# The ninth transposed one-hot column of an edge group copied from PSUM by VectorE, at the head of its group, instead of by ScalarE

## The chip, the cores and the metric

The kernel runs on one core of a Trainium2 chip. Its time is the time of one execution on the device in microseconds (us). Before the change three runs gave 6067.23, 6084.72 and 6085.08 us; the median is 6084.72.

## The reference

The reference is a network of four layers on x, 128 blocks of 128 nodes with 128 features. What matters here is the second layer, whose edges make the work that the change touches; the third and fourth stand beside it in the same loop.

```python
x = x + _L0_gnn_ref(_layernorm(x), adj, ...)          # attention over each block of 128 nodes
x = x + _L0_ffn_ref(_layernorm(x), ..., edge_index)   # 524,288 edges, below
x = x + _L1_gnn_ref(_layernorm(x), adj, ...)          # 8-head attention and a feed-forward part
x = x + _L1_ffn_ref(_layernorm(x), ...)               # shared expert + top 2 of 8 experts

# in _L0_ffn_ref (HEADS = NUM_EXPERTS = 4)
h = (x_flat @ W_gat).reshape(M, HEADS, NUM_EXPERTS)
e = leaky_relu((h * att_src).sum(-1)[src] + (h * att_dst).sum(-1)[dst], negative_slope=0.2)
ee = jnp.exp(e - segment_max(e, dst)[dst])
alpha = ee / (segment_sum(ee, dst)[dst] + 1e-16)
agg = segment_sum(h[src] * alpha[:, :, None], dst).reshape(M, 16) + b_gat
scores = _layernorm(agg, ln_gamma, ln_beta).reshape(M, HEADS, NUM_EXPERTS).mean(1)
# softmax over the top 2 of the 4 scores weights four experts' GELU feed-forward outputs
```

## The kernel before

The first quarter of the time computes the first layer and the outputs of all four experts of the second, while VectorE sorts the edges by destination. Then comes one fused loop over 32 chunks of four blocks (`iteration(i, G, D, E, F, H)`, with `each_iteration` unrolling i = 0 to 3 and 32 to 35 and looping over 4 to 31). In iteration i the stages handle different chunks: G the edges of chunk i, D the second layer's gate and the third layer's scores of chunk i - 1, E its context and output of chunk i - 2, F its feed-forward part and the router of chunk i - 3, H the shared expert of chunk i - 4. Iteration 0 has G alone, iteration 1 G and D, iteration 2 also E, iteration 3 also F. Behind the loop the eight routed experts run tile by tile.

The sorted edges of a block of 128 destinations are cut into groups of 9 x 128 edges (`GT = 9`). There are 256 groups, two for each block: `first_group(q)` and one turn of the loop in `other_groups(q)`, for q = 0 to 3, so eight groups in an iteration. Between these calls each engine's program has the other stages' work, in an order written out by hand. Each engine runs its own program strictly in order and waits on semaphores; `Steps` only counts: `VG.at(g, "weights")` is the value that the semaphore has when VectorE has done the step "weights" of group g.

A group g takes these steps:

- GpSimd gathers 9 x 128 rows of the sources (L606), SyncE moves them into a ring of eight slots (L498).
- VectorE has made the one-hot matrix `Og` of the group's destinations, edges on the partitions, two groups ahead (L1585, `onehot_rows`).
- TensorE transposes its columns: the first eight (`transposed_rows`, L1031, into `OTp`) at the end of the group before, the ninth (L1052, into `OT8`, a piece of the PSUM bank p5) at the head of group g. Both pieces are copied by ScalarE to `words` in SBUF as bf16 (`copy`, L642, called in L770 and L771; 128x128 for the ninth, 128x1024 for the eight).
- TensorE adds the sums of the group before into PSUM (`sums_of`, L1045), waits for the ninth's copy and then does 27 small matmuls (L1059) that give every edge the score term of its destination, in `d8`, which lies in p5 too. Then it transposes the first eight columns of group g + 1 (L1031).
- VectorE waits for these 27 matmuls and computes the weights (L1641, L1642) and the weighted rows in three parts (L1644, L1646, L1647), then the one-hot matrix of group g + 2 (L1585).

VectorE's work between the groups, in its own order: behind `first_group(0)` the sums of the block (L1679), the choice of two experts and the gate's normalisation (L1697 to L1717) and a context (L1672, L1673); behind `other_groups(0)` the experts' outputs (L1732) and a normalisation (`stats`, ending in L1378); behind `other_groups(1)` a mask, a sum, a normalisation and the routing slots (to L1625); behind `first_group(2)` a maximum (L1667), another normalisation and a sum (L1760); behind `other_groups(2)` a sum, a normalisation and a maximum; behind `first_group(3)` a context and a maximum; behind `other_groups(3)` a context, a maximum and the router.

TensorE's work behind `first_group(1)`: the shared expert's first half (L1154, with four GELUs by ScalarE, L814), the feed-forward's second half (L1162, 32 matmuls), then the transposes of the normalised rows `xn` (L907), which ScalarE makes in L761 after its two DMA issues of L744 and L747. Behind `other_groups(0)` it has L1127, four matmul pairs of L1138 and a context (L1099); behind `first_group(0)`, `first_group(3)` and `other_groups(3)` a context of 16 matmuls (L1099) and transposes (L1094). ScalarE's exps of a whole score tile (L785) stand ahead of its part of `other_groups(2)`, `first_group(3)`, `other_groups(3)` and the next `first_group(0)`.

At the head of an iteration each engine loads five group bounds from SBUF into registers (L1632 on VectorE).

Of the kernel before, what the change touches and what calls it, by code (L numbers as in the profile page):

```python
# [14 lines left out]
P = 128  # L15
Q = 4
T = Q * P
GT = 9
# [64 lines left out]
def program(nc, a, NB, NE):  # L83
# [34 lines left out]
    with ExitStack() as ctx:  # L118
        def sb(name, shape, dt=F32):
            return ctx.enter_context(nc.sbuf_tensor(name, shape, dt))  # L120
# [4 lines left out]
        def sem(name):  # L125
            return ctx.enter_context(nc.semaphore(name))
# [62 lines left out]
        parts = sb("parts", [P, 2 * NB])  # L189
# [34 lines left out]
        OTf = words[:, :].bitcast(BF16)[:, 0:GT * P]  # L224
# [82 lines left out]
        OT8 = p5[:, P:P + P // 2].bitcast(BF16)  # L307
# [27 lines left out]
        passed = sem("passed")  # L335
# [50 lines left out]
        AE = Steps(sem("scalar_e"), [f"{s}{e}" for e in range(E0) for s in ("gelu0_", "gelu1_", "y")], first=0)  # L386


        VG = Steps(sem("vector_g"), ["weights", "parts", "onehot_after_next"])
        TG = Steps(sem("tensor_g"), ["T8", "sums_of_last", "dstscore", "next_T"])  # L390
        AG = Steps(sem("scalar_g"), ["T8", "next_T"])


        qs = range(Q)
# [240 lines left out]
        def _(act):  # L635
# [3 lines left out]
            def copy(steps, i, name, dst, src, *waits):  # L639
                for st, what in waits:  # L640
                    act.wait_ge(st.sem, st.at(i, what))
                act.activation(dst, src, ACT.Copy).then_inc(steps.sem, 1)  # L642
# [109 lines left out]
            act.wait_ge(TG.sem, TG.at(-1, "next_T"))  # L752
            act.activation(OTf[:, 0:8 * P], OTp, ACT.Copy).then_inc(AG.sem, AG.n)
            act.wait_ge(d_split, 1)
# [9 lines left out]
            def iteration(i, G, D, E, F, H):  # L764
# [2 lines left out]
                    starts_of = [act.value_load(gstart[0:1, bass.ds(i * Q + q, 1)], min_val=2 * q, max_val=2 * NP - 4) for q in range(Q + 1)]  # L767

                def group(g):
                    copy(AG, g, "T8", OTf[:, 8 * P:GT * P], OT8, (TG, "T8"))  # L770
                    copy(AG, g, "next_T", OTf[:, 0:8 * P], OTp, (TG, "next_T"))  # L771

                def first_group(q):
                    if G:
                        group(starts_of[q])

                def other_groups(q):
                    if G:
                        with act.Fori(starts_of[q] + 1, starts_of[q + 1]) as g:
                            group(g)  # L780
# [116 lines left out]
        def _(pe):  # L897
# [128 lines left out]
            def og(g):  # L1026
                return Og[:, bass.ds(g % OGS, 1), :, :].rearrange("p o k e -> p (o k) e")

            def transposed_rows(g):
                for k in range(8):  # L1030
                    m = pe.transpose(OTp[:, k * P:(k + 1) * P], og(g)[:, k, :], identb[:, :])  # L1031
                return m

            pe.wait_ge(VG.sem, VG.n)
            transposed_rows(0).then_inc(TG.sem, TG.n)

            def iteration(i, G, D, E, F, H):
# [4 lines left out]
                def sums_of(g, q):  # L1042
                    values = V3h[:, bass.ds(g % 2, 1), :, :, :]
                    for k in range(GT):
                        m = pe.matmul(sums[:, q * 3 * VW:(q + 1) * 3 * VW], og(g)[:, k, :],  # L1045
                                      values[:, :, :, k, :].rearrange("p o s f -> p (o s) f"), start=False, stop=False,
                                      skip_group_check=True)
                    return m

                def group(g, block, q, first=False):  # L1050
                    pe.wait_ge(VG.sem, VG.at(g - 1, "weights"))
                    pe.transpose(OT8, og(g)[:, 8, :], identb[:, :]).then_inc(TG.sem, 2 if first else 1)  # L1052
                    if not first:
                        pe.wait_ge(VG.sem, VG.at(g - 1, "parts"))
                        sums_of(g - 1, q).then_inc(TG.sem, 1)
                    pe.wait_ge(AG.sem, AG.at(g, "T8"))
                    for k in range(GT):
                        for part in range(3):
                            m = pe.matmul(d8[:, k * 8:(k + 1) * 8], OT[:, k, :],  # L1059
                                          dm3[:, bass.ds(block, 1), part, :].rearrange("p o f -> p (o f)"),  # L1060
                                          start=(part == 0), stop=(part == 2))
                    m.then_inc(TG.sem, 1)
                    pe.wait_ge(VG.sem, VG.at(g - 1, "onehot_after_next"))
                    transposed_rows(g + 1).then_inc(TG.sem, 1)

                def first_group(q):
                    if G:
                        group(starts_of[q], i * Q + q, (q - 1) % Q, first=isinstance(i, int) and i + q == 0)
                    elif D and q == 0:
                        last = pe.value_load(gstart[0:1, NB:NB + 1], min_val=2, max_val=2 * NP - 4)  # L1070
                        pe.wait_ge(VG.sem, VG.at(last - 1, "parts"))
                        sums_of(last - 1, Q - 1).then_inc(TG.sem, TG.n)

                def other_groups(q):
                    if G:
                        if q == 0 and D:
                            pe.wait_ge(VD.sem, VD.at(d, "agg"))
                        pe.matmul(sums[:, q * 3 * VW:(q + 1) * 3 * VW], onesb[:, :], zerob[:, 0:3 * VW], start=True, stop=False, skip_group_check=True)
                        with pe.Fori(starts_of[q] + 1, starts_of[q + 1]) as g:
                            group(g, i * Q + q, q)  # L1080
# [214 lines left out]
        def _(vec):  # L1295
# [8 lines left out]
            def do(chain, ins, bare=False):  # L1304

                chain.count(ins)
                chain.wait(vec)
                if bare:
                    vec.sem_inc(passed, 1)

            def sig(steps, i, name, ins, bare=False):
                ins.then_inc(steps.sem, 1)
                vec.wait_ge(steps.sem, steps.at(i, name))
                if bare:
                    vec.sem_inc(passed, 1)
# [267 lines left out]
            def onehot_rows(g):  # L1583
                dst = ring_dst[:, bass.ds(g % RING, 1), :].rearrange("p o k -> p (o k)").unsqueeze(2).broadcast_to([P, GT, P])
                return vec.scalar_tensor_tensor(Og[:, bass.ds(g % OGS, 1), :, :].rearrange("p o k e -> p (o k) e"),  # L1585
                                                dst, pair_base[:, bass.ds(g >> 1, 1)],
                                                iota[:, :].unsqueeze(1).broadcast_to([P, GT, P]), ALU.subtract, ALU.is_equal)
# [3 lines left out]
            vec.wait_ge(ring_filled, 2)  # L1591
            onehot_rows(1).then_inc(VG.sem, VG.n)
            vec.wait_ge(rows_out, 16)
# [33 lines left out]
            def iteration(i, G, D, E, F, H):  # L1627
# [6 lines left out]
                def group(g):  # L1634
                    cg.turn(g)
                    rows = ring[:, bass.ds(g % RING, 1), :, :].rearrange("p o k (h f) -> p (o k h) f", h=H0)
                    values = V3[:, bass.ds(g % 2, 1), :, :, :]
                    value = lambda s_: values[:, :, s_, :, :].rearrange("p o k (h f) -> p (o k h) f", h=H0)
                    high = lambda s_: V3h[:, bass.ds(g % 2, 1), s_, :, :].rearrange("p o k (h f) -> p (o k h) f", h=H0)
                    vec.wait_ge(TG.sem, TG.at(g, "dstscore"))  # L1640
                    sig(VG, g, "weights", vec.tensor_tensor(pairw[:, :, :], rows[:, :, 0:7:6], d8.rearrange("p (k o) -> p k o", o=2), ALU.mult))  # L1641
                    do(cg, vec.tensor_tensor(weight[:, :], pairw[:, :, 0], pairw[:, :, 1], ALU.max))  # L1642
                    vec.wait_ge(TG.sem, TG.at(g - 1, "sums_of_last"))
                    vec.tensor_tensor(value(0), rows[:, :, 1:6], weight[:, :].unsqueeze(2).broadcast_to([P, GT * H0, 1 + E0]), ALU.mult).then_inc(ring_freed, 1)  # L1644
                    vec.wait_ge(ring_freed, g + RING + 1)
                    do(cg, vec.tensor_tensor(value(1), value(0), high(0), ALU.subtract))  # L1646
                    vec.tensor_tensor(value(2), value(1), high(1), ALU.subtract).then_inc(VG.sem, 1)  # L1647
                    vec.wait_ge(ring_filled, g + 3)
                    onehot_rows(g + 2).then_inc(VG.sem, 1)
                    cg.end()  # L1650

                def first_group(q):
                    if G:
                        group(bounds[q])

                def other_groups(q):
                    if G:
                        vec.sem_inc(passed, 1)
                        with vec.Fori(bounds[q] + 1, bounds[q + 1]) as g:
                            group(g)  # L1660
# [236 lines left out]
```

## Time and profile before

| | |
|---|---|
| median of three runs | 6084.72 us |
| the profiled execution's own time | 6082.06 us |
| its span in the profile | 6080.3 us |
| TensorE busy | 4336.4 us (71%) |
| VectorE busy | 3572.8 us (59%) |
| GpSimd busy | 2880.7 us (47%) |
| ScalarE busy | 2464.3 us (41%) |
| ScalarE's copy of eight columns (L642) | 256 times, 1024 ns |
| VectorE's one-hot matrix (L1585) | 258 times, 1419 ns |

The profile is one execution. Busy time leaves out register, branch and semaphore instructions. In a timeline row the first number is the start in us from the start of the span, the second the length; consecutive instructions of one line are merged into a row with their count (x27). In brackets stands how long the engine was idle ahead of it and whose work ended that; "issue" means that the profile shows nothing it waited for. PE is TensorE's matmul, PEld its weight load, DVE VectorE, ACT ScalarE, POOL GpSimd, SP SyncE; an engine with a q is its queue. PEclk is the share of full clock that TensorE was granted, 1.0 being 2.4 GHz.

### The profile page before, as it was taken

The page shows a single profiled execution, that of the slowest core. Times are in us where ns is not written, and L with a number is a line of the kernel's source. Part 1 is how long each engine was busy: PE and PEld are TensorE (multiplying, and loading weights), DVE is VectorE, ACT ScalarE, POOL GpSimd, SP SyncE. Part 2 cuts the span into 40 slices and gives each one's busy share as a digit, 9 for nine tenths or more (in the row PEclk, how much of TensorE's full clock was granted, in tenths as well). Part 3 has the DMA queues.
Part 4 walks back from the last instruction along what each step waited for, and adds up shares of the span by engine and source line. Part 5 has one row for each costly group of instructions (what it writes and reads, how often), then busy time and mean ns, then how long its engine had stood idle before and what let it go on. Part 6 is the DMA issues. An engine that isn't in the chain of part 4 may idle for free.

```text
span 6080.3 us, 110284 instructions
## 1 busy us (share of the span) xinstructions
PE 4336.4 (71%) x28700; PEld 3095.7 (51%) x28701; DVE 3572.8 (59%) x10075; ACT 2464.3 (41%) x4956; POOL 2880.7 (47%) x2892
## 2 busy tenths in 40 slices
PE   2777687874267777777777777777777777729994
PEld 1555455553145555555555555555555555417773
DVE  8888888875346656655655665665665565512223
ACT  1545555552133433443443443443344343414441
POOL 0000000000777775666566566566566566765552
PEclk8888888877566767776776776776677677769997
DMA  3010000003222322222222222222222222234447
GB/s 104 35 35 28 34 28 34 28 33 69 35 37 34 43 34 29 38 31 29 38 32 29 38 31 29 35 34 29 29 38 32 29 37 55 81 97 142 140 139 219
DMA packets 462756, 315.31 MB, mean 52 GB/s; under 512 B 168766, under 2 KB 397422, under 8 KB 461950
## 3 DMA queue, kind: packets, MB, share of 16 engines
q0 software_dynamic: 91712, 67.57, 11.2%
q1 hardware_dynamic: 270126, 183.79, 10.6%
q10 hardware_dynamic: 100624, 60.96, 3.8%
q14 instruction: 223, 1.83, 0.1%
q8 instruction: 71, 1.16, 0.1%
HBM read 187.57 MB, written 95.43 MB: 47 GB/s over the span
## 4 chain that ended last, share of the span: by engine, by line
PE 38%; DVE 29%; issue 13%; ACT 9%; POOL 5%; DVEq 4%; DMA 2%; SPq 1%; ACTq 0%; POOLq 0%
PE pS L1087 4%; PE p L1289 4%; DVE spare L1330 4%; PE p L1099 4%; PE pS L931 3%; POOL xslot L615 3%; ACT big L785 2%; PE psG L1282 2%; PE pS L1282 2%; PE p L943 2%; PE p L1059 2%; DVE X L1732 2%; PE psG L1031 2%; POOL spare L606 2%; DVE nb_ L1361 1%
## 5 line engine op out<-in xcount | busy, mean ns | idle before, releaser
L606 POOL DMA_INDIRECT spare<-node_rows,gidx x2322 | 2329.2, 1003 | 1244.5 <-issue 669.8
L1330 DVE TENSOR_TENSOR spare<-spare 128x2048 f32<-128x2048 f32 (+1 forms) x442 | 749.0, 1744 | 34.4 <-ACT spare L650 27.4
L591 POOL PARTITION_ALL_REDUCE gmall<-gmx x1 | 2.3, 2312 | 1419.6 <-DVE gmx L1507 1419.6
L1059 PE MATMUL p<-dm,words 128*128 (+1 forms) x6912 | 242.7, 168 | 557.4 <-ACT words L642 553.8
L1059 PEld LDWEIGHTS p<-dm,words 128*128 128x128 bf16 x6912 | 215.2, 101 | 586.6 <-issue 350.9
L642 ACT ACTIVATE words<-psG 128x1024 bf16<-128x1024 bf16 x256 | 262.2, 1024 | 615.9 <-PE psG L1031 614.1
L1585 DVE SCALAR_TENSOR_TENSOR Og<-ring_dst,pair_base,iota 128x1152 bf16 (+1 forms) x258 | 366.1, 1419 | 143.4 <-SPq L501 104.5
L1641 DVE TENSOR_TENSOR pairw<-ring,p 128x72 f32<-128x72 f32 x256 | 59.8, 234 | 646.1 <-PE p L1059 379.9
L1099 PEld LDWEIGHTS p<-vext,spare 128*128 128x128 f32 x2048 | 398.2, 296 | 50.7 <-issue 43.7
L626 POOL DMA_INDIRECT yrows<-big,small x288 | 283.4, 984 | 271.2 <-DVE sm L1831 198.9
L1099 PE MATMUL p<-vext,spare 128*128 128x17 f32 x2048 | 401.1, 345 | 8.2 <-DVE bufC L1673 4.7
L642 ACT ACTIVATE spare<-p 128x512 f32<-128x512 f32 x256 | 149.5, 596 | 600.4 <-PE p L1094 598.2
L1667 DVE TENSOR_REDUCE nmax<-pS 128x8 f32<-128x1024 f32 x128 | 156.7, 1224 | 321.1 <-PE pS L1087 317.5
L785 ACT ACTIVATE big<-pS,nmax 128x128 f32<-128x128 f32 x1024 | 277.7, 383 | 144.9 <-DVE nmax L1667 144.9
L1031 PE MATMUL psG<-identb,Og 128*128 128x128 bf16 x2056 | 255.0, 278 | 86.8 <-DVE pairw L1641 43.8
L615 POOL DMA_INDIRECT xslot<-spare x256 | 258.6, 1010 | 111.3 <-issue 110.4
L1837 DVE TENSOR_TENSOR big<-p,small 128x512 f32<-128x512 f32 x72 | 49.8, 692 | 402.5 <-PE p L1289 402.5
L1045 PE MATMUL psG<-spare,Og 128*128 x2304 | 244.3, 202 | 55.7 <-DVE spare L1647 42.9
L931 PE MATMUL pS<-xTb,big 128*128 128x512 f32 x512 | 274.2, 663 | 0.0
L1289 PE MATMUL p<-spare,hid 128*128 128x128 f32 x2304 | 269.0, 275 | 0.0
L1289 PEld LDWEIGHTS p<-spare,hid 128*128 128x128 f32 x2304 | 262.9, 192 | 0.0
L943 PE MATMUL p<-big,hid 128*128 128x128 f32 x2048 | 262.7, 281 | 0.0
(411 smaller groups left out, 9446.0 us busy)
## 6 DMA issues: line engine op xcount, KB each, us to landing
spare<-in_m_W SPq DMA_DIRECT2D x148, 256.0 KB, 2.9
spare<-node_rows,gidx POOLq DMA_INDIRECT x2322
expert_rows<-yb SPq DMA_DIRECT2D x32, 1024.0 KB, 4.3
yb<-expert_rows ACTq DMA_DIRECT2D x32, 1024.0 KB
ring<-spare SPq DMA_DIRECT2D x258, 126.0 KB
ring<-xslot SPq DMA_DIRECT2D x74, 264.0 KB, 3.2
spare<-yrows SPq DMA_DIRECT2D x32, 512.0 KB, 8.8
spare<-xrows SPq DMA_DIRECT2D x32, 268.0 KB, 3.1
```

The costliest lines, as they stand in the source:

```text
L606: pool.indirect_dma_start(out=stage[:, h, 0, k, :], out_offset=None, in_=node_rows, in_offset=bass.IndirectOffsetOnAxis(ap=gidx[:, h, k:k ...
L615: pool.indirect_dma_start(out=xslot, out_offset=bass.IndirectOffsetOnAxis(ap=row[:, ROW + o:ROW + o + 1].bitcast(U32), axis=0), in_=row[:, ...
L642: act.activation(dst, src, ACT.Copy).then_inc(steps.sem, 1)
L785: m = act.activation(pexp[:, k, :], pS[:, k, :], ACT.Exp, bias=nmax[:, q, k:k + 1])
L931: pe.matmul(pS[:, 4 * f:4 * f + 4, :], w["f_W1"][:, e, f, :], xTb[:, :], start=True, stop=True).then_inc(TE.sem, 1)
L943: m = pe.matmul(p7[:, q * P:(q + 1) * P], hid[:, f, q * P:(q + 1) * P], w["f_W2"][:, e, f, :], start=False, stop=(f == 1), skip_group_chec ...
L1031: m = pe.transpose(OTp[:, k * P:(k + 1) * P], og(g)[:, k, :], identb[:, :])
L1059: m = pe.matmul(d8[:, k * 8:(k + 1) * 8], OT[:, k, :], dm3[:, bass.ds(block, 1), part, :].rearrange("p o f -> p (o f)"), start=(part == 0) ...
L1099: m = pe.matmul(ctxp[:, head * (HD + 1):(head + 1) * (HD + 1)], PTs[:, head, :], vext[:, q, head, :], start=True, stop=True)
L1289: m = pe.matmul(out[:, q * P:(q + 1) * P], hid1[:, f, q * P:(q + 1) * P], tile_W2[h][:, f, :], start=(f == 0 and q == 0), stop=(f == FC - ...
L1330: m = vec.tensor_tensor(y[o], x[0], x[1], op)
L1585: return vec.scalar_tensor_tensor(Og[:, bass.ds(g % OGS, 1), :, :].rearrange("p o k e -> p (o k) e"), dst, pair_base[:, bass.ds(g >> 1, 1) ...
```

## The change

ScalarE no longer copies the ninth transposed column. VectorE does, as the first instruction of its own part of group g, ahead of its wait for the score matmuls. The counts of steps follow: VectorE has four steps a group, ScalarE one. TensorE waits, ahead of the 27 matmuls of L1059, for ScalarE's copy of the first eight columns (which the wait for the ninth implied) and for VectorE's copy of the ninth.

```diff
-        VG = Steps(sem("vector_g"), ["weights", "parts", "onehot_after_next"])
+        VG = Steps(sem("vector_g"), ["T8", "weights", "parts", "onehot_after_next"])
         TG = Steps(sem("tensor_g"), ["T8", "sums_of_last", "dstscore", "next_T"])
-        AG = Steps(sem("scalar_g"), ["T8", "next_T"])
+        AG = Steps(sem("scalar_g"), ["next_T"])
...
                 def group(g):
-                    copy(AG, g, "T8", OTf[:, 8 * P:GT * P], OT8, (TG, "T8"))
                     copy(AG, g, "next_T", OTf[:, 0:8 * P], OTp, (TG, "next_T"))
...
                         sums_of(g - 1, q).then_inc(TG.sem, 1)
-                    pe.wait_ge(AG.sem, AG.at(g, "T8"))
+                    pe.wait_ge(AG.sem, AG.at(g - 1, "next_T"))
+                    pe.wait_ge(VG.sem, VG.at(g, "T8"))
                     for k in range(GT):
...
                     high = lambda s_: V3h[:, bass.ds(g % 2, 1), s_, :, :].rearrange("p o k (h f) -> p (o k h) f", h=H0)
+                    vec.wait_ge(TG.sem, TG.at(g, "T8"))
+                    vec.sem_inc(passed, 1)
+                    vec.tensor_copy(OTf[:, 8 * P:GT * P], OT8).then_inc(VG.sem, 1)
                     vec.wait_ge(TG.sem, TG.at(g, "dstscore"))
```

## Rows read from the trace of the kernel before

**Rows 1.** The page, part 4: the chain that ended last, by engine.

```profile
PE 38%; DVE 29%; issue 13%; ACT 9%; POOL 5%; DVEq 4%; DMA 2%; SPq 1%; ACTq 0%; POOLq 0%
```

**Rows 2.** The chain's longest pieces over the whole span: start us, us, what.

```profile
2039.99 3.59 PE p L1099 x16
...
5057.55 3.59 PE p L1099 x16
```

**Rows 3.** Waits, window 2039 to 5100: us in total, times, longest us.

```profile
PE p L1059 <- ACT words L642: 470.3, 158, 8.7
```

**Rows 4.** Timeline, TensorE, groups C0 to D1: start us, us, what [idle before <-releaser].

```profile
3038.80 1.03 PE L1059 MATMUL p<-dm,words 128*128 x27 [1.40 <-ACT words L642]
...
3049.58 0.83 PE L1059 MATMUL p<-dm,words 128*128 x27 [3.35 <-ACT words L642]
...
3068.06 1.08 PE L1059 MATMUL p<-dm,words 128*128 x27 [8.60 <-ACT words L642]
...
3082.67 0.88 PE L1059 MATMUL p<-dm,words 128*128 x27 [2.64 <-ACT words L642]
```

**Rows 5.** Source line L642: duration ns min/median/max, first and last start us.

```profile
L642 ACT ACTIVATE words<-p x256: 253/278/348, 1541.5 to 5171.0; 128x128 bf16<-128x128 bf16 x128
```

**Rows 6.** Timeline, VectorE, groups C0 to D1.

```profile
3038.71 0.19 DVE L1625 TENSOR_REDUCE meta<-spare 128x4 f32<-128x32 f32 x1
...
3040.05 0.23 DVE L1641 TENSOR_TENSOR pairw<-ring,p 128x72 f32<-128x72 f32 x1 [1.15 <-PE p L1059]
...
3053.95 0.69 DVE L1760 TENSOR_TENSOR X<-p,X 128x512 f32 x1 [0.23 <-DVE nbias L1378]
...
3064.15 1.22 DVE L1667 TENSOR_REDUCE nmax<-pS 128x8 f32<-128x1024 f32 x1
...
3078.71 1.22 DVE L1667 TENSOR_REDUCE nmax<-pS 128x8 f32<-128x1024 f32 x1 [4.67 <-PE pS L1087]
```

**Rows 7.** Timeline, TensorE, groups A0 to B1.

```profile
3098.21 1.08 PE L1059 MATMUL p<-dm,words 128*128 x27 [1.81 <-ACT words L642]
...
3108.32 0.88 PE L1059 MATMUL p<-dm,words 128*128 x27
...
3119.56 2.08 PE L1138 MATMUL p<-spare,a_W 128*128 128x512 f32 x2 [5.70 <-ACT dn L642]
...
3123.14 1.90 PE L1099 MATMUL p<-vext,spare 128*128 128x17 f32 x16
...
3125.56 1.03 PE L1059 MATMUL p<-dm,words 128*128 x27 [0.21 <-ACT words L642]
...
3132.58 3.84 PE L1162 MATMUL p<-a_W,spare 128*128 128x128 f32 x32
...
3137.40 0.66 PE L907 MATMUL p<-ident,xn 128*128 128x128 f32 x4 [0.98 <-ACT xn L761]
...
3139.10 0.66 PE L907 MATMUL pS<-ident,bufC 128*128 128x128 f32 x4 [0.39 <-DVE bufC L1673]
```

**Rows 8.** Timeline, VectorE, groups A0 to B0.

```profile
3101.78 0.23 DVE L1641 TENSOR_TENSOR pairw<-ring,p 128x72 f32<-128x72 f32 x1 [7.00 <-issue]
...
3119.17 0.29 DVE L1673 TENSOR_TENSOR bufC<-p,ones_zero 128x128 f32<-128x128 f32 x1
...
3134.13 0.20 DVE L1378 SCALAR_TENSOR_TENSOR nbias<-mv,rs 128x4 f32<-128x4 f32 x1
```

**Rows 9.** The chain, window 3090 to 3145: VectorE's queue loading a loop bound.

```profile
3101.21 0.19 DVEq L1632
```

**Rows 10.** Timeline, ScalarE, behind group B0.

```profile
3132.37 0.69 ACT L814 ACTIVATE hid<-pS,m_b 128x512 f32<-128x512 f32 x1 [0.17 <-PE pS L1154]
...
3135.70 1.65 ACT L761 ACTIVATE xn<-X,nbias,rs 128x128 f32 x4 [2.64 <-issue]
```

**Rows 11.** Windows: stretch, length, busy PE, PEld, DVE, ACT, POOL, then PEclk, DMA share, GB/s.

```profile
3026.00:3142.00 116.00, 87.33 (x643) 61.75 (x640) 68.46 (x237) 47.65 (x100) 71.99 (x72) 0.72 0.25 32
3068.00:3078.00 10.00, 9.94 (x61) 7.63 (x62) 3.39 (x8) 1.62 (x2) 7.72 (x8) 0.50 0.25 25
```

## The prediction

> **What bounds the kernel now.** I read the page first: its chain of work is spread, 38% TensorE, 29% VectorE, 13% issue [rows 1], so no one engine is the bound; the order of the waits is. The longest pieces of the chain [rows 2] show the structure: the same TensorE step (L1099) comes back from 2039.99 to 5057.55 in 26 periods, 116.06 us each. That is one iteration of the fused loop with all its stages, in which eight edge groups are handled. So the question is what the change does to one such period; whatever it is comes 28 times (iterations 4 to 31), and in part in iterations 1 to 3.
>
> Then the table of waits over these periods [rows 3]: TensorE's first score matmul (L1059) waits 470.3 us for ScalarE's copy into words. Divided by (5100 - 2039) / 116.06 = 26.4 periods this is 17.8 us a period. That is the wait the change takes away. Last the timelines of one period, engine by engine [rows 4 to 9], to see what stands at each of the eight groups in its place. I call the groups A0, A1 (first and other group of block 0), B0, B1, C0, C1, D0, D1. The period that I follow begins for groups C0 to D1 at 3038 and for the A0 to B1 behind them at 3098.
>
> **What the change does.** It removes 256 ScalarE copies of 278 ns [rows 5] and adds 256 VectorE copies. The matmuls of L1059 now wait for a VectorE instruction that stands at the head of VectorE's own group, so it runs only when VectorE has finished all that it does ahead of that group; TensorE is in order, so all behind L1059 on its queue waits too. Before, VectorE was needed only behind L1059. Nothing else moves: no DMA, no SP or POOL instruction; the ring of gathered rows only gets emptied later.
>
> The price of the copy (128x128 bf16 from PSUM) has no row. Nearest is VectorE's context product, 128x128 from PSUM in 0.29 [rows 8]; below it the 128x72 product of L1641, 0.23, above it the 512-column sum of L1760, 0.69 [rows 6]. I take 0.25, bounds 0.17 and 0.35. Then about 0.1 to TensorE and, at the other end, from the end of L1059 to L1641: 38.80 + 1.03 to 40.05, that is 0.22 [rows 4, 6]. L1059 itself is 0.83 to 1.08. So where VectorE comes to a group with TensorE standing, VectorE itself loses about 0.4 gap + 0.25 + 0.1 + 1.03 + 0.22 less the gap of about 0.5 that it has now: 1.5 us.
>
> The Trainium skill says (VectorE: DVE Perf Modes, section Specifications) that ScalarE lies nearer to PSUM than VectorE. The trace bears no price for that: 0.29 on VectorE against ScalarE's 0.278 for 128 columns [rows 8, 5]. Were the VectorE copy twice as long, five copies on the path of a period would make 1.3 us of it, 36 us in all.
>
> **Group by group.** Times are of the period shown.
>
> A0. VectorE, after its router work, comes round its loop and loads five loop bounds (L1632); the last such row ends at 3101.40 and L1641 starts at 3101.78, 7.00 behind VectorE's last busy instruction [rows 8, 9]. L1059 started at 3098.21, 1.81 behind a ScalarE wait [rows 7]. Now the copy is at about 3101.65, L1059 at 3102.0 (+3.8) and L1641 at 3103.4: VectorE +1.7. TensorE's 3.8 is not on the path, since the next thing it needs is VectorE at A1.
>
> A1. VectorE has a long run of selection and normalisation here and ends with L1673 at 3119.46 [rows 8]; TensorE did L1059 at 3108.32 [rows 7], under that cover. Now the copy is at 3119.46 + 1.7 + 0.4 = 3121.55 and L1059 at 3121.9, 13.6 late. VectorE: +1.5, now +3.2. TensorE: from L1059 at 3108.32 to the L1138 of 3119.56 are 11.24 us, of which 5.70 are idle [rows 7]; the 5.5 of work remain: that L1138 comes at 3127.4, L1099 ends near 3133. This is still ahead of VectorE at B0, so hidden.
>
> B0. This is the term that decides. VectorE adds the experts' outputs and normalises, ending at 3134.33 [rows 8], +3.2 = 3137.5. TensorE did L1059 at 3125.56 [rows 7]. Now the copy ends at 3138.0 and L1059 starts at 3138.1: 12.5 late. Behind it stand L1154, the four GELUs of ScalarE and L1162, all of which ran beside VectorE's normalisation. L1162 ends at 3132.58 + 3.84 = 3136.42 now [rows 7], so at 3148.9; the last GELU ends at 3133.06, so at 3145.6, and xn then needs the two DMA issues ahead of it (it starts 1.37 behind the norm at 3134.33 now) and its 1.65: 3148.6 [rows 8, 10]. The transposes of xn (L907, 3137.40) come at about 3148.9: +11.5. The 0.39 wait for VectorE's context at 3139.10 goes [rows 7]: +11.1. B1 then has VectorE waiting already, as now; all engines are 11.1 late.
>
> C0. TensorE waited 1.40 for ScalarE, to 3038.80 [rows 4]. VectorE ends its slot work at 3038.90 [rows 6], so the copy ends near 3039.4 and L1059 is at 3039.6: +0.8.
>
> C1. TensorE waited 3.35, for ScalarE's exp, to 3049.58 [rows 4]. VectorE has the maximum, a normalisation and L1760 ahead of it, to 3054.64 [rows 6]: L1059 at 3055.4 (+5.8), VectorE +1.5. The 5.8 is covered, as TensorE stood idle anyway before D0.
>
> D0. The 8.60 wait looks like the prize [rows 4]. But VectorE's path to it is no shorter: L1667 ends at 3065.37 [rows 6], +1.5 = 3066.9, the copy and L1059 follow at 3067.5 against 3068.06: 0.6 won, and that also takes back C1's 1.5.
>
> D1. VectorE ends L1667 at 3079.93 and has nothing more; L1059 can start at 3080.55 instead of 3082.67 [rows 4, 6]: 2.1 won.
>
> Sum of a period: +11.1 + 0.8 - 0.6 - 2.1 = **+9.2 us**. Of 17.8 us of waits that are removed, 2.7 are won, since VectorE is late in the others; and 11.1 are lost where there was no wait at all. 28 x 9.2 = 258. In iterations 1 to 3 stages are missing (the GELUs and L1162 behind B0 first of all): I put 10 us for them, from 0 to 25. The rest of the span is untouched. The profiled execution took 6082.06, 2.7 below the median of the three shown, 6084.72. 6082 + 258 + 10 = **6350 us**.
>
> **The clock, the largest unknown.** TensorE's granted clock is 0.50 (1.2 GHz of 2.4) through the ten us behind the wait at D0 and 0.72 over the period [rows 11]. L1099 takes 3.59 there and 1.90 at 3123.14 [rows 2, 7]. TensorE's idle time moves: about 3.5 instead of 8.60 before D0, half a us before D1, 10 us before L1059 of A1, 5 before B0. I take no change, and as bounds: L1099 at both D0 and D1 at the upper level, -3.4; L1162 at the lower, +3.8.
>
> **The rivals.**
> Warmer: with the gaps before D0 and D1 short, both L1099 run at 1.90. A period costs 5.8: 6082 + 162 + 10 = 6254. For it: the gap before D1 falls to half a us. Against: the clock stays at 0.50 through ten us of nearly unbroken work behind D0 [rows 11]. Chance 0.12.
> Colder: with the gap of 5 us before B0, L1162 runs at 1.2 GHz, 7.7 instead of 3.84. A period costs 13.0: 6082 + 364 + 10 = 6456. For it: after the idle time before D0 the clock is low. Against: L1138 before B0 follows a gap of 5.70 already. Chance 0.09. The Trainium skill (TensorE: Matmul & The Clock Gate, section on oscillation in real kernels) says that idle gaps between bursts put the array back to its lower clock, so each burst begins slow; the trace agrees at D0.
> Faster than before: TensorE's lateness at B0 does not reach the end, because the pipeline behind has slack, and only the won waits remain: 0.8 - 0.6 - 2.1 = -1.9 a period, 6082 - 53 = 6029. It decides from the point where the lateness at B0 costs under 1.9. For it: TensorE is busy only 87.33 of 116 us [rows 11]. Against: the idle places behind B0 are waits for VectorE and ScalarE, which the same L907 feeds. Chance 0.04.
> No effect: gathers or the ring pace the groups. Against: they get slower demand only. 6082, chance 0.02.
> The forecast has 0.73.
>
> **Numbers.** About 0.3% (18 us) is what a measurement of this kernel can tell from no change. The range 6240 to 6440 takes in the warmer case, half the way to the bound of the colder one, the copy's bounds (five copies x 0.1 x 28 = 14) and the early iterations; outside lie the colder, faster and no-effect cases, some 0.15, and some of the forecast's own tail. Slower 0.95, same 0.01, faster 0.04.
>
> **What would show it.** In the timeline after: the period of L1099 at D1 becomes 125.3; L1059 at A1 waits about 10 us and at B0 about 5 for VectorE's copy; L1641 follows L1059 by 0.2 at every group; L1059 at D1 starts within 1 us of its transposes; L907 behind B0 follows L1162 with a wait for xn of under 0.5. It is wrong if TensorE's wait at B0 is under 2 us, if the waits before D0 and D1 shrink by more than 3 and 2.5, or if the lengths of L1099 and L1162 change.

## The result, and the profile after

The kernel after takes 6212.92 us (median of four runs, 6210.4 to 6222.0) against 6082.78 us before (6067.23 to 6085.08): ratio 1.0222, 95% interval 1.0202 to 1.0242. It is slower, as forecast, but by 130 us and not by 268; the time lies below the range that was given. The profiled span grew from 6080.3 to 6211.1 us.

The first view is the page, part 4 (the chain that ended last, by engine) and two groups of part 5 (busy time, mean ns of one, idle time before them and what ended it), kernel after:

```profile
PE 40%; DVE 30%; issue 13%; POOL 6%; DVEq 4%; ACT 3%; DMA 2%; SPq 1%; POOLq 0%; ACTq 0%
...
L1059 PE MATMUL p<-dm,words 128*128 (+1 forms) x6912 | 244.1, 168 | 1247.9 <-DVE words L1642 1244.4
...
L1642 DVE COPY words<-p 128x128 bf16<-128x128 bf16 x256 | 57.4, 224 | 493.7 <-PE p L1051 220.4
```

The copy itself is the cheapest part of the matter: 224 ns each on VectorE (forecast 250) where ScalarE took 278 [rows 5]. The chain [rows 1] lost ScalarE, 9% to 3%, and gave it to TensorE, VectorE and GpSimd. The waits say the rest. Kernel after, window 2080 to 5200 (us in total, times, longest):

```profile
PE p L1059 <- DVE words L1642: 1010.0, 180, 11.9
```

470.3 us of waits for ScalarE's copy [rows 3] have become 1010.0 us of waits for VectorE's: 17.8 us a period before, 1010.0 / (3120 / 120.98) = 39.2 after. Not all of that is on the path. The timelines of one period tell which part is; TensorE after, groups B0, B1, C0, C1, D0, D1, A0, A1 in this order (start, length, what, idle before and whose work ended it):

```profile
3299.84 1.08 PE L1059 MATMUL p<-dm,words 128*128 x27 [7.30 <-DVE words L1642]
...
3310.66 0.60 PE L906 MATMUL p<-ident,xn 128*128 128x128 f32 x4
...
3313.27 0.83 PE L1059 MATMUL p<-dm,words 128*128 x27
...
3327.04 1.06 PE L1059 MATMUL p<-dm,words 128*128 x27 [1.84 <-DVE words L1642]
3345.06 0.88 PE L1059 MATMUL p<-dm,words 128*128 x27 [9.12 <-DVE words L1642]
3356.99 1.08 PE L1059 MATMUL p<-dm,words 128*128 x27 [4.63 <-DVE words L1642]
3358.83 3.59 PE L1099 MATMUL p<-vext,spare 128*128 128x17 f32 x16
3368.88 0.83 PE L1059 MATMUL p<-dm,words 128*128 x27 [0.78 <-DVE words L1642]
3370.72 1.95 PE L1099 MATMUL p<-vext,spare 128*128 128x17 f32 x16 [0.20 <-ACT big L784]
3386.36 1.08 PE L1059 MATMUL p<-dm,words 128*128 x27 [5.65 <-DVE words L1642]
...
3406.05 0.88 PE L1059 MATMUL p<-dm,words 128*128 x27 [11.74 <-DVE words L1642]
```

Against [rows 4, 7] the wait ahead of L1059 is now 7.30 at B0 (0.21 before), 11.74 at A1 (none), 9.12 at C1 (3.35), and shorter where VectorE is early: 4.63 at D0 (8.60), 0.78 at D1 (2.64). The row that no step of the forecast had is the second L1099: 1.95 us behind D1, where it was 3.59 in every period before [rows 2].

VectorE of the same period, behind its last normalisation ahead of B0, its last maximum ahead of D0, and at A1:

```profile
3299.05 0.16 DVE L1378 SCALAR_TENSOR_TENSOR nbias<-mv,rs 128x4 f32<-128x4 f32 x1
3299.47 0.23 DVE L1642 COPY words<-p 128x128 bf16<-128x128 bf16 x1 [0.26 <-DVE nbias L1378]
...
3355.12 1.22 DVE L1670 TENSOR_REDUCE nmax<-pS 128x8 f32<-128x1024 f32 x1
3356.61 0.23 DVE L1642 COPY words<-p 128x128 bf16<-128x128 bf16 x1 [0.27 <-DVE nmax L1670]
...
3405.02 0.29 DVE L1676 TENSOR_TENSOR bufC<-p,ones_zero 128x128 f32<-128x128 f32 x1
3405.76 0.23 DVE L1642 COPY words<-p 128x128 bf16<-128x128 bf16 x1 [0.46 <-DVE bufC L1676]
```

The copy stands 0.26 to 0.46 behind whatever VectorE was doing, and L1059 starts 0.14 behind its end (3299.70 to 3299.84). So L1059 is tied to the end of VectorE's previous stage. That is the change, seen in two rows.

**A table of one period.** The table has the length of each stretch between marks, as the mean of 26 periods from 2039 on, before and after. "s B0" is the start of L1059 at B0; "w A1" VectorE's first row behind it (L1641, after: L1644); norm the end of L1378 ahead of B0; xn the transposes L907 behind B0; max the end of the second maximum ahead of D0; router the end of VectorE's router work behind D1 (L1785).

| stretch | before | after | difference | forecast |
|---|---|---|---|---|
| router to w A0 | 7.00 | 8.76 | +1.77 | +1.7 |
| w A0 to w A1 | 18.42 | 19.49 | +1.07 | +1.5 |
| w A1 to norm | 14.32 | 14.44 | +0.12 | 0 |
| norm to s B0 | -8.87 | 0.63 | +9.50 | +9.3 |
| s B0 to xn | 11.88 | 11.03 | -0.85 | -1.0 |
| xn to s B1 | 4.09 | 2.62 | -1.47 | -0.4 |
| s B1 to s C0 | 13.31 | 13.78 | +0.47 | +0.8 |
| s C0 to s D0 | 29.26 | 28.81 | -0.45 | -0.6 |
| s D0 to s D1 | 14.55 | 12.16 | -2.39 | -2.1 |
| s D1 to router | 12.09 | 9.26 | **-2.83** | **0** |
| period | 116.05 | 120.98 | +4.93 | +9.2 |

The forecast column is that of the prediction, cut at the same marks. Nine rows agree within about a microsecond; the last misses by 2.8.

The remainder of the span: the four passes of one row ahead of the periodic part (L1679, after: L1682) lie where these two views show it, first before, then after (count, min/median/max ns, first and last start):

```profile
L1679 DVE TENSOR_REDUCE ones_zero<-psG x4: 400/401/401, 1644.4 to 1946.3; 128x80 f32<-128x240 f32 x4
```

```profile
L1682 DVE TENSOR_REDUCE ones_zero<-psG x4: 397/398/400, 1645.1 to 1944.6; 128x80 f32<-128x240 f32 x4
```

From the first to the last of the four are 301.9 us before and 299.5 after: iterations 1 to 3 became 2.4 us shorter, where the forecast had put 10 longer. Head +0.7, iterations 1 to 3 -2.4, the 28 periods +135.3 (4.83 each over all 28; the 26 of the table give 4.93), what follows them -2.8: together +130.8, the difference of the spans.

### The profile page after: what moved, and what is told of

Read it like the earlier page. It is cut to its first block, busy times and chain, and to the rows that moved or that the text cites. A ratio compares the mean times of both kernels' runs of the same rounds, so it can differ in the third digit from the quotient of the medians.

```text
span 6211.1 us, 110701 instructions
## 1 busy us (share of the span) xinstructions
PE 4064.4 (65%) x28637; PEld 2967.7 (48%) x28701; DVE 3616.7 (58%) x10331; ACT 2417.0 (39%) x4700; POOL 2820.5 (45%) x2892
## 4 chain that ended last, share of the span: by engine, by line
PE 40%; DVE 30%; issue 13%; POOL 6%; DVEq 4%; ACT 3%; DMA 2%; SPq 1%; POOLq 0%; ACTq 0%
PE p L1289 4%; DVE spare L1330 4%; PE pS L1087 3%; POOL spare L606 3%; PE p L1059 3%; PE pS L930 3%; PE psG L1030 3%; POOL xslot L615 3%; PE p L1099 2%; PE psG L1282 2%; PE pS L1282 2%; PE p L942 2%; DVE nmax L1670 2%; PE p L1162 2%; DVE X L1735 2%
## 5 line engine op out<-in xcount | busy, mean ns | idle before, releaser
L606 POOL DMA_INDIRECT spare<-node_rows,gidx x2322 | 2271.2, 978 | 1433.0 <-SPq L502 780.6
L1059 PE MATMUL p<-dm,words 128*128 (+1 forms) x6912 | 244.1, 168 | 1247.9 <-DVE words L1642 1244.4
L1059 PEld LDWEIGHTS p<-dm,words 128*128 128x128 bf16 x6912 | 215.5, 101 | 1284.1 <-DVE words L1642 758.8
L642 ACT ACTIVATE words<-psG 128x1024 bf16<-128x1024 bf16 x256 | 262.9, 1027 | 1434.3 <-PE psG L1030 1433.3
L1099 PEld LDWEIGHTS p<-vext,spare 128*128 128x128 f32 x2048 | 345.3, 261 | 33.5 <-issue 26.1
L642 ACT ACTIVATE spare<-p 128x512 f32<-128x512 f32 x256 | 149.5, 596 | 537.2 <-PE p L1094 533.1
L1099 PE MATMUL p<-vext,spare 128*128 128x17 f32 x2048 | 351.8, 319 | 7.0 <-ACT big L784 5.1
L1642 DVE COPY words<-p 128x128 bf16<-128x128 bf16 x256 | 57.4, 224 | 493.7 <-PE p L1051 220.4
L1644 DVE TENSOR_TENSOR pairw<-ring,p 128x72 f32<-128x72 f32 x256 | 59.8, 233 | 333.1 <-PE p L1059 319.9
```

Of the source, the lines that this page charges most:

```text
L606: pool.indirect_dma_start(out=stage[:, h, 0, k, :], out_offset=None, in_=node_rows, in_offset=bass.IndirectOffsetOnAxis(ap=gidx[:, h, k:k ...
L1059: m = pe.matmul(d8[:, k * 8:(k + 1) * 8], OT[:, k, :], dm3[:, bass.ds(block, 1), part, :].rearrange("p o f -> p (o f)"), start=(part == 0) ...
L1099: m = pe.matmul(ctxp[:, head * (HD + 1):(head + 1) * (HD + 1)], PTs[:, head, :], vext[:, q, head, :], start=True, stop=True)
```

## The experiments

Two questions. First, is the loss really the copy at one group, B0? Second, why did the L1099 behind D1 get short: is it the shorter gap ahead of D1, or something else that the change did? My theory: the late B0 costs 7 to 9 us a period, and the copy by VectorE at D1 gives back 2 us directly and 2 to 3 by the clock behind it. The rivals are in each expectation. The copy was given a counter of its own, so that each of the eight places can have either engine:

```diff
-        AG = Steps(sem("scalar_g"), ["T8", "next_T"])
+        AG = Steps(sem("scalar_g"), ["next_T"])
+        T8S = Steps(sem("ninth"), ["T8"], first=0)
...
-                    pe.wait_ge(AG.sem, AG.at(g, "T8"))
+                    pe.wait_ge(AG.sem, AG.at(g - 1, "next_T"))
+                    pe.wait_ge(T8S.sem, T8S.at(g, "T8"))
...
+                    if at in BY_VECTOR:
+                        ninth(g)
```

Here `ninth(g)` is VectorE's wait and copy. Below only the list of places is given. All times are medians of four runs (ten for b0_back), a ratio is to runs of the kernel before on the same chip, and a period is the mean from L1059 at D1 to the next one, over the same 26 as above.

**b0_back**: the kernel after, B0 by ScalarE again (`BY_VECTOR` = all but B0).

> The kernel after, with the ninth column of B0 alone copied by ScalarE again. Theory (lateness at B0): TensorE's first score matmul L1059 of B0 then follows its transpose, at which it arrives about 7 us before VectorE's copy came; it is still late by A1's share. A period falls from 121.0 by about 6.5 us, to 114.5, the time to about 6031 us. Rival (the loss is spread over the seven other groups, or is the clock): the period falls by under 2 us and the time stays over 6155 us.

Measured 6065.86 us, 0.9977 of before (0.9967 to 0.9988). The loss is gone: 147 us for one copy of eight. The period went from 120.98 to 115.45, by 5.53, less than the 6.5 expected, and the time came 35 us above the expected 6031. "norm to s B0" fell by 6.98 (0.63 to -6.35); 0.7 us of it was lost again between L1059 at C0 and VectorE at C1 (17.94 to 18.65).

**a1b0_back**: A1 and B0 by ScalarE.

> The kernel after, with the ninth columns of A1 and B0 copied by ScalarE, the other six of a period by VectorE. Theory: L1059 of B0 is back 8.8 us ahead of VectorE's normalisation, where it was (9.5 us won), A1 gives back 1.3, and of the 2.3 us that the late B0 saved behind it all go: a period of about 112.5 us, about 5975 us. Rival (A1's lateness is fully hidden and only B0 counts): as the kernel with B0 alone back, within 5 us.

Measured 5992.11 us, 0.9864 (0.9847 to 0.988), period 112.72. The rival, that A1 is covered and worth nothing, falls: with B0 free, A1's lateness of TensorE is the next one on the path. VectorE reaches A1 0.52 behind the end of its stage ahead of it, where it was 1.91 in b0_back, and "norm to s B0" went from -6.35 to -8.29.

**b0_only**: the kernel before, B0 alone by VectorE (`BY_VECTOR = [("f", 1)]`). This is the one term of +9.3 by itself.

> The kernel before, with the ninth column of B0 alone copied by VectorE. Theory (lateness at B0 alone makes the loss, and it adds up with the other terms): L1059 of B0 comes 9.5 us later, 0.63 behind the end of the normalisation; of that 2.4 us are saved again up to L1059 of B1, as in the kernel after. A period grows by about 7.1 us to 123.1, the time to about 6278 us. Rival (the slack behind B0 absorbs it): under 2 us a period, under 6135 us.

Measured 6269.34 us, 1.0323 (1.0306 to 1.034), period 122.88 of an expected 123.1. TensorE's row at B0 in its period (timeline, b0_only):

```profile
3086.12 1.11 PE L1064 MATMUL p<-dm,words 128*128 x27 [10.02 <-DVE words L1642]
```

Here the wait is 10.02 against 0.21 [rows 7]. B0 by itself costs more (1.0323) than all eight together (1.0222): by the two ratios the other seven give back 1.0%, some 60 us.

**d1_only** and **d1_back**: before with D1 by VectorE, and after with D1 by ScalarE.

> The kernel before, with the ninth column of D1 alone copied by VectorE. Theory (the short gap before L1059 at D1 keeps TensorE's clock at 2.4 GHz behind it): the wait gives 2.4 us and L1099 behind D1 runs in 1.95 instead of 3.59, with its followers 2.8 us in all: 5.2 us a period, about 5937 us. Rival 1 (only the wait goes, the clock comes from the shorter idle time before D0, which this kernel leaves at 8.60): L1099 stays 3.59, 2.1 to 2.4 us a period, 6016 to 6024 us. Rival 2: ScalarE or VectorE takes the gain back later, 6083 us.

> The kernel after, with the ninth column of D1 alone copied by ScalarE again. Theory (the gap before L1059 at D1 costs itself and TensorE's clock behind it): the gap is about 3 us again, L1099 behind D1 takes 3.59 again; a period grows by 4.2 to 5.2 us, to about 125.5, near what the prediction had, 6330 to 6358 us. Rival (the clock behind D1 is set by the shorter gap before D0): L1099 stays at 1.95, the period grows by 2.4 us, 6280 us.

d1_only measured 5975.74 us, 0.9832 (0.9816 to 0.9849). The interval from D0 to D1 fell by 2.07, and that from D1 to the router by 2.15: L1099 did become 1.95, as the theory said, but the period fell by 3.4 and not by 5.2, and the time stayed 39 us above the expected 5937. d1_back measured 6304.04 us, 1.0376 (1.0349 to 1.0402), period 124.38, also short of its 125.5 and of 6330 us: the stretch from D1 to the router is 11.44 there, 2.18 more than after, but 0.65 less than the 12.09 of before. TensorE at D1 in the two, d1_only first (timeline):

```profile
3038.85 0.82 PE L1064 MATMUL p<-dm,words 128*128 x27 [0.86 <-DVE words L1642]
3040.68 1.95 PE L1104 MATMUL p<-vext,spare 128*128 128x17 f32 x16 [0.20 <-issue]
```

```profile
3041.34 0.82 PE L1064 MATMUL p<-dm,words 128*128 x27 [2.72 <-ACT words L645]
3043.22 3.59 PE L1104 MATMUL p<-vext,spare 128*128 128x17 f32 x16 [0.24 <-issue]
```

The same sixteen matmuls take 1.95 where the gap ahead of D1's L1059 is 0.86 and 3.59 where it is 2.72. In all 26 periods it was 1.95 in d1_only and 3.59 in d1_back. One kernel stands between: b0_only, with a gap of 2.72 too, took 2.87 to 3.59 (mean 3.11), so the length of that gap does not settle it alone. The windows over them (us, busy time of PE, PEld, DVE, ACT, POOL with counts, PEclk, DMA share, GB/s) of before (the first ends just ahead of L1059 at D1), after and d1_back:

```profile
3079.50:3082.40 2.90, 0.53 (x13) 0.40 (x11) 0.44 (x1) 2.90 (x11) 2.29 (x3) 0.98 0.21 13
3084.00:3088.00 4.00, 3.89 (x21) 3.65 (x19) 2.65 (x5) 1.02 (x1) 2.00 (x3) 0.50 0.28 44
```

```profile
3370.00:3373.00 3.00, 2.80 (x25) 2.58 (x25) 1.95 (x6) 1.53 (x3) 2.14 (x3) 0.97 0.31 45
3359.00:3362.00 3.00, 3.00 (x15) 3.00 (x16) 2.24 (x4) 1.00 (x1) 2.39 (x3) 0.50 0.35 54
```

```profile
3043.00:3047.00 4.00, 3.79 (x18) 3.79 (x19) 2.61 (x5) 1.02 (x1) 3.39 (x3) 0.50 0.29 44
```

The granted clock is 0.50 (1.2 GHz) behind D1 in before and d1_back, 0.97 (next to 2.4 GHz) in after; behind D0 it stays 0.50 in after too, although the gap there fell from 8.60 to 4.63. In before the clock had come up too, to 0.98 in the 2.90 us ahead of D1's L1059, most of them idle; it is back at 0.50 behind the gap of 2.64. So what the change did at D1 is not to raise the clock but to keep it. TensorE is busy for 3.89 of 4.00 us at 0.50 and for 2.80 of 3.00 at 0.97, so what went ahead of the stretch tells the two apart, and not how busy TensorE is within it. The Trainium skill (TensorE: Matmul & The Clock Gate, section "HAM oscillation — how this bites in real kernels") says that idle gaps send the array back to its lower clock; the pair 0.86 and 2.72 agrees with it, and the 3.00 busy of 3.00 at 0.50 shows that it need not come back soon.

**fill_d1**: is it the gap itself? The kernel before, with eleven dense matmuls of constants into a free bank ahead of D1's L1059; they compute nothing that is used.

```diff
+                    if fill and D:
+                        pe.wait_ge(VD.sem, VD.at(d, "ctx0"))
+                        for _ in range(11):
+                            pe.matmul(pB1[:, :], identb[:, :], identb[:, :].unsqueeze(1).broadcast_to([P, Q, P]), start=True, stop=True)
                     pe.wait_ge(AG.sem, AG.at(g, "T8"))
```

> The kernel before, with 11 bf16 matmuls of 512 columns into the free context bank put in front of L1059 of D1, where TensorE waits 2.64 us for ScalarE anyway; the wait itself stays. They compute nothing that is used. Theory (clock): the granted clock stays at 1.00 over D1, L1099 behind it takes 1.95 instead of 3.59, a period loses 2.8 us: about 6005 us. Rival (the 2.8 us are no matter of the clock but of the order of waits behind D1): L1099 stays at 3.59 and the time at 6083 us or a little over it.

Measured 6029.09 us, 0.9921 (0.9904 to 0.9937), between the two expectations. TensorE of it (timeline):

```profile
3046.94 2.54 PE L1059 MATMUL p<-identb 128*128 128x512 bf16 x11
3049.73 0.83 PE L1063 MATMUL p<-dm,words 128*128 x27 [0.25 <-ACT words L642]
3051.62 2.65 PE L1103 MATMUL p<-vext,spare 128*128 128x17 f32 x16 [0.23 <-issue]
```

and the clock within the fill, within L1103 and behind it (windows of the same kernel):

```profile
3047.00:3049.00 2.00, 2.00 (x14) 0.92 (x11) 0.06 (x1) 2.00 (x8) 1.39 (x3) 1.00 0.11 8
3052.00:3054.00 2.00, 2.00 (x15) 2.00 (x15) 1.42 (x3) 0.45 (x1) 1.18 (x2) 0.67 0.29 74
3053.00:3059.00 6.00, 6.00 (x16) 3.66 (x17) 2.63 (x5) 0.60 (x1) 2.53 (x4) 0.50 0.20 29
```

The gap is gone (0.25), yet the context takes 2.65, between 1.95 and 3.59 (mean 2.67, from 1.95 to 3.00), and the clock falls to 0.50 in its midst, with TensorE busy for 6.00 of the next 6.00 us; so an idle gap is not all that brings the lower clock here. The copy came from ScalarE as before, so that the shorter context is the clock's alone: 0.92 us of the 1.64 that d1_only shows. That TensorE's work ahead of the context changes its clock there is shown; what of it is the length of the gap and what is the rest stays open.

**d0d1**: before, with D0 and D1 by VectorE at the heads of their groups.

> The kernel before, with the ninth columns of D0 and D1 copied by VectorE at the head of their groups. Theory: D1 gives 3.4 us a period as alone; at D0 VectorE comes 2.1 us ahead of ScalarE's old copy (0.64 behind its maximum instead of 2.69), so 2 us more: a period of about 110.6 us, about 5920 us. Rival (D0's 2 us are lost to VectorE's L1641 or the clock, as TensorE was in its slower state there): as D1 alone, 5976 us.

Measured 5894.5 us, 0.9703 (0.9687 to 0.9719), period 109.48. The idea of the change was good at two of its eight places. a1b0_back, which has these two and A0, B1, C0 and C1 besides, stands at 0.9864: those four together cost 1.6%; which of them is not told apart. L1059 at D0 comes 0.74 behind the second maximum and no longer 2.69, and at D1 11.85 behind that and no longer 14.55.

**early**: as d0d1, but D0's copy no longer stands at the head of its group: VectorE makes it right behind C1's group, ahead of the third layer's sum, normalisation and maxima.

```diff
                 other_groups(2)
+                if G and ("f", 3) in EARLY:
+                    ninth(bounds[3])
```

> The kernel before, with D1 copied by VectorE at the head of its group, and D0 by VectorE as soon as it is through with C1's group, ahead of the third layer's sum, normalisation and maximum. Theory (what counts is when the copying engine comes to it, not which engine it is): L1059 of D0 starts about 8 us earlier, and it, the transposes and L1099 are done before exp(1) ends; the chain goes on with L1094 at the end of exp(1), 5.6 us earlier, less 0.4 us by which VectorE's maximum is later; with D1's 3.4 us a period of about 107.5 us, about 5837 us. Rival (something else, the ring of gathered rows or ScalarE, holds D0 to D1 as soon as the wait goes): no better than the kernel with D0 and D1 at their heads.

Measured 5806.09 us, 0.9553 (0.9537 to 0.9569), period 106.24; 5837 us were expected. TensorE at D0 and what follows (timeline, early):

```profile
3073.22 1.03 PE L1064 MATMUL p<-dm,words 128*128 x27
3075.08 3.59 PE L1104 MATMUL p<-vext,spare 128*128 128x17 f32 x16
3081.52 1.11 PE L1099 MATMUL p<-ident,big 128*128 128x128 f32 x4 [2.84 <-ACT big L789]
```

L1059 (here L1064) at D0 starts with no wait at all; it starts 5.87 us before the second maximum ends, where it was 2.69 behind that end. The wait has moved behind the context, to ScalarE's exp, and is 2.84.

**fill_d0** and **early_fill**: the same question of the clock at D0. fill_d0 is the kernel before with 30 dense matmuls of constants ahead of D0's L1059; early_fill is early with 12 between the context and the next scores, in the gap of 2.84.

```diff
                     context(TD, 0)
+                    for _ in range(12):
+                        pe.matmul(pT, identb[:, :], identb[:, :].unsqueeze(1).broadcast_to([P, Q, P]), start=True, stop=True)
                     probs_and_scores(1)
```

> The kernel before, with 30 bf16 matmuls of 512 columns into the context bank (nothing uses them) in front of L1059 of D0, behind the third layer's sum, where TensorE stands idle 8.60 us for ScalarE; the wait stays. Theory (clock): TensorE comes to D0 at 2.4 GHz, and the chain from D0 to D1, all on the path, is shorter by what its matmuls gain: L1099 up to 1.6, the score matmuls L1087 up to 1.7, 2 to 4 us a period, 5966 to 6022 us. Rival (the clock falls behind D0 whatever was ahead of it, as it does behind C1): the chain keeps its 14.55 us, 6070 to 6080 us.

> The kernel with D0 early and D1 by VectorE, with 12 such matmuls into the transposes' bank between the context of D0 (L1099) and the transposes that wait 2.84 us there for ScalarE's exp(1). Theory (clock): the chain from the end of exp(1) to D1 runs at the upper level from its start, 1.5 to 2.5 us a period less, about 5750 us. Rival (the clock in this stretch is not set by the gap): as without them, within 10 us of 5806.

fill_d0 measured 6020.17 us, 0.9906 (0.989 to 0.9923). TensorE of it (timeline):

```profile
3041.29 6.65 PE L1059 MATMUL p<-identb 128*128 128x512 bf16 x30 [0.42 <-DVE bufD L1769]
3049.49 1.05 PE L1063 MATMUL p<-dm,words 128*128 x27 [1.55 <-ACT words L642]
3051.20 3.58 PE L1103 MATMUL p<-vext,spare 128*128 128x17 f32 x16
```

and the clock within the fill and within the context behind it (windows of the same kernel):

```profile
3042.00:3047.00 5.00, 5.00 (x25) 2.29 (x24) 4.09 (x20) 1.51 (x4) 3.78 (x5) 1.00 0.22 12
3052.00:3054.00 2.00, 2.00 (x12) 2.00 (x11) 1.42 (x3) 0.47 (x1) 1.70 (x2) 0.50 0.32 25
```

The fill runs at clock 1.00, and after a gap of 1.55 the context is back at 0.50 in this period; over the 26 periods it took 1.95 to 3.59, mean 2.61. The stretch from D0 to D1 is 12.84 on average (14.55 before) and the time just within the theory's 5966 to 6022, so the fill helps at D0, though not in every period.

early_fill measured 5776.46 us, 0.9508 (0.9492 to 0.9524), the fastest kernel of all: 295 us below before on that chip (6071.44), though short of the 5750 that the theory had. Its fill (timeline):

```profile
3068.95 4.67 PE L1250 MATMUL p<-identb 128*128 128x512 bf16 x12
3073.46 0.60 PE L1099 MATMUL p<-ident,big 128*128 128x128 f32 x4
```

and the clock in the fill and behind it (windows of the same kernel):

```profile
3069.00:3073.00 4.00, 4.00 (x11) 1.38 (x11) 2.66 (x7) 4.00 (x12) 3.09 (x4) 0.52 0.24 19
3074.00:3077.00 3.00, 3.00 (x18) 1.84 (x16) 1.21 (x4) 0.92 (x2) 2.39 (x3) 1.00 0.23 13
```

The fill takes 4.67 us at 0.52 and the work behind it runs at 1.00. From router to router its periods are mostly 103.6, 108.5 and 105.4 us, over and over, where early has mostly 105.8: L1099 behind D1 takes 3.3 us and not 1.95 in 7 of the 26, with a gap of 0.86 ahead of it in all, so part of what the fill gains is lost again there. On average the fill still gains: the two profiled spans are 15.9 us apart (5807.3 and 5791.4), 13.8 of them in the 28 periods and 2.9 in iterations 1 to 3. The medians are some 27 us apart by the two ratios; the profiled execution was the slowest of the four in either kernel.

## Why the prediction was wrong

Its direction, its place and its biggest term were right. Point by point:

1. The price of the copy. Taken as 0.25, measured 0.224. The sentence of the Trainium skill (VectorE: DVE Perf Modes, section Specifications) that ScalarE lies nearer to PSUM bore no price here: VectorE was the faster of the two by 54 ns, and the 36 us worked out for a copy twice as long did not come.
2. A0, A1 and B0. +1.77, +1.07 and +9.50 for +1.7, +1.5 and +9.3. b0_only shows the last by itself. The signs that the prediction named came in kind: L1059 at A1 waits 11.74 us (about 10 was named), at B0 7.30 (about 5). The colder rival did not come: the gap before B0 is there, but L1162 takes 3.84 at clock 1.00 in all 26 periods, as before.
3. B0 to B1. xn's transposes followed sooner by 0.85 (forecast 1.0), but B1's L1059 came 1.47 sooner behind them and not 0.4. One row explains half of that: the nine matmuls L1045 ahead of B1 take 1.46 us before and 0.83 after (L1044), with hardly a change over the 26 periods, both at clock 1.00. The windows over them, before and after:

```profile
3140.04:3141.50 1.46, 1.46 (x12) 0.94 (x13) 0.00 (x0) 0.52 (x2) 0.00 (x0) 1.00 0.75 248
```

```profile
3312.43:3313.26 0.83, 0.83 (x14) 0.55 (x10) 0.23 (x1) 0.56 (x1) 0.53 (x2) 1.00 0.46 28
```

VectorE is idle beside the slower nine, and the DMA share (0.75 and 0.46 in these two) does not tell them apart: its mean over the 26 periods is 0.54 before and 0.77 after, and a1b0_back has 1.45 us at 0.27. What differs is their spacing. Before, the nine start 0.15 to 0.19 us apart; after, the first five start 0.03 apart and the last four 0.15. Why those five come faster was not tried.

4. C0 and C1, as forecast within 0.4. The stretch from L1059 at C0 to VectorE at C1 is the one that differs from period to period, 16.0, 17.6 or 19.1 us; the whole period, from L1059 at D1 to the next, then is between 117.5 and 122.9, where that of before is always 115.8 to 116.4. That was not forecast, nor is its cause settled.
5. D0 and D1. The stretches that end with L1059 at D0 and at D1 became shorter by 0.45 and 2.39, forecast 0.6 and 2.1. The wait before D0 shrank by 3.97 (8.60 to 4.63). That is more than the 3 that the prediction named as a sign of being wrong; but its own figure of 3.5 in place of 8.60 would have been one too, so this sign told nothing. The other, a changed length of L1099, is the next point.
6. **The step that failed** is the one in the part on the clock: "I take no change". The prediction saw that the gap before D1 would fall to half a microsecond, named the L1099 there as what could change and priced the gain in the bounds (-3.4 for both), and then took zero. The L1099 behind D1 fell from 3.59 to 1.95 us and what follows it became shorter too: -2.83 a period, 28 x 2.83 = 79 us. d1_back, with the gap back, has 3.59 in all periods; d1_only has 1.95 in the kernel before. The two agree that some 2.2 of the 2.83 hang on D1's copy. The other 0.65 stays won in d1_back, where the four score matmuls L1087 behind D1's context take 3.04 us at a mean clock of 0.69; in the kernel before they take 3.67 at 0.57. So the clock is in that part too, but D1's gap is not its cause, and no run here shows what is. The argument that stopped me was that the clock "stays at 0.50 through ten us of nearly unbroken work behind D0" [rows 11]. The row is true, but it is of another place: it is D0 whose context is at the lower level, and it did not change, 3.59 after as well. The row ends at 3078; from 3079.50 on the clock was at 0.98 [window above], and it was D1's own gap that stood between that and the 0.50 behind it. The warmer rival was half right: at D1, not at D0. It had put the two together, and with D1 alone at the upper level the sum is 9.2 - 2.8 = 6.4.
7. Iterations 1 to 3. "I put 10 us for them, from 0 to 25"; the two rows of L1679 and L1682 give -2.4. The kernels with one place moved show the two parts: these three iterations take 309.2 us in b0_only, 7.3 more than before, and 296.0 in d1_only, 5.9 less. So B0 costs some 2.4 us an iteration here and 6.8 in a full period, and the win at D1 comes against it. The number was not worked out from a row, and it was 12 us off.

The sum: of the 4.27 by which the period was forecast too long (9.2 less 4.93) the clock behind D1 is 2.83, the stretch before B1 1.07, and the eight other rows of the table 0.37 together. Over 28 periods that is 79, 30 and 10 us; with 12 for iterations 1 to 3, 3 for the periods outside the table and 2 for head and tail it is 136 of the 268 - 131 = 137 us of the miss. The range failed with it, since its lower end, 6240, held only the warmer case and none of the misses that went the same way.

## What to carry to other kernels

In this kernel the worth of moving a small evacuation copy between engines was decided by the queue in which it stands and not by its price: the same 0.2 us copy cost +3.2% at B0, where VectorE came late to it, and gave -1.7% at D1, where VectorE had nothing to do, so choose the engine place by place, and issue the copy ahead of the engine's next long stage where the order allows it (early, with D1's, -4.5%). When a change moves a gap of the TensorE, look at each gap by itself, and at the granted clock behind it, in place of one answer for all; the gap at D1 that fell from 2.64 to 0.86 was worth as much behind it (2.15) as in it (2.07). And where two terms of a sum can move the same way, the range has to hold them together.

## What the runs showed of the hardware

- A copy of 128x128 bf16 from PSUM: 224 ns on VectorE (mean of 256), 278 ns on ScalarE [rows 5].
- The same sixteen matmuls of 17 columns took 3.59 us at clock 0.50 and 1.95 at 0.97 to 1.00, and twelve dense ones of 512 columns 4.67 us at 0.52, where eleven took 2.54 at 1.00.
- Dense filling matmuls ahead of a gap or in it helped in part only: 2.67 for 3.59 behind D1, 2.61 behind D0 on average, and a fill of 6.65 us at full clock with a gap of 1.55 behind it was followed by 0.50 again.
- The length of the gap ahead of D1's L1059 did not settle the clock behind it alone. With 0.86 the context took 1.95 in d1_only but 3.3 in 7 of 26 periods of early_fill, with 0.25 it took 1.95 to 3.00 (fill_d1), and with 2.72 it took 3.59 (d1_back) or 2.87 to 3.59 (b0_only).
- The same nine small matmuls (L1045) took 1.46 us where they started 0.15 to 0.19 us apart and 0.42 to 0.83 where some or all followed faster, at clock 1.00 each time.
- The loop of the kernel after, and of some of the experiments, has several kinds of period (117.5 to 122.9 in after; 108.5, 105.4, 103.6 in early_fill), which that of before does not, so a difference read from one pair of periods can be off by over 2%; means over many were needed.
